# A token tower with a mixture of experts: exponentials moved behind the expert loop, and a last stage with its norm on ScalarE and its first product in split passes

## The diff under test

In the expert loop `gates`, `differences` and `gate_values` move from between the rounds to behind the loop, followed by one Silu of a single element on ScalarE. VectorE's register load and copy of the first weights are done one block ahead, behind hT. TensorE's register load moves behind the first product. The 16 zero blocks that fill the experts' tails are issued with every second block of four rounds, where they were issued with every block of two.

In the last stage the norm goes from VectorE to ScalarE, as scale and bias; GpSimd forms the bias. The gain and the bias of the norm are folded into the first product's weights and bias. That product is formed in three passes over parts of its two factors (high and low), where it was one product in f32; ScalarE copies out the high part and VectorE subtracts to get the low part.

```diff
@@ expert loop, SyncE
-                with sp.Fori(FILL_ROUND, FILL_ROUND + 2) as i:
+                with sp.Fori(FILL_ROUND, FILL_ROUND + 4) as i:
                     for t in units_of(i):
-                        rows_in_filling(t)
+                        rows_in(t)
+                        if t.q % 2:
+                            fill(4 * i + t.q // 2 - 4 * FILL_ROUND)
@@ expert loop, TensorE
                 def expert_block(a, b, c):
-                    if c:
-                        at = pe.value_load(TABLE[0:1, ds(c.u + FOFF, 1)], min_val=0, max_val=(E - 1) * DH)
                     if b:
...
                         last.then_inc(X.up_psum, 1)
+                    if c:
+                        at = pe.value_load(TABLE[0:1, ds(c.u + FOFF, 1)], min_val=0, max_val=(E - 1) * DH)
@@ expert loop, ScalarE
-                streamed(act, act_up, NBLK, 8, {}, {GATE_ROUND: gates})
+                streamed(act, act_up, NBLK, 8)
+                gates()
+                nc.scalar.activation(warm_out[:, :], warm_in[:, :], ACT.Silu)
@@ expert loop, VectorE
+                def first_weights(t):
+                    at = dve.value_load(TABLE[0:1, ds(t.u + EOFF, 1)], min_val=0, max_val=(E - 1) * EW)
+                    later(dve, X.eh_ready, t.u - 3)
+                    later(dve, X.yo_ready, t.u - 3)
+                    nc.vector.tensor_copy(w1_blk[t.q % 4], w1[:, ds(at, EW)]).then_inc(X.w1_ready, 1)
+
                 def expert_block(t, _, c):
                     if t:
-                        at = dve.value_load(TABLE[0:1, ds(t.u + EOFF, 1)], min_val=0, max_val=(E - 1) * EW)
-                        later(dve, X.eh_ready, t.u - 3)
-                        later(dve, X.yo_ready, t.u - 3)
-                        nc.vector.tensor_copy(w1_blk[t.q % 4], w1[:, ds(at, EW)]).then_inc(X.w1_ready, 1)
                         dve.wait_ge(X.xT_psum, t.u + 1)
...
                                                 lnb[:, 0:1], ALU.mult, ALU.add).then_inc(X.hT_ready, 1)
+                        if not isinstance(t.u, int) or t.u + 1 < NBLK:
+                            first_weights(Unit(t.u + 1, t.n, (t.q + 1) % 8))
...
+                first_weights(Unit(0, 0, 0))
                 skewed(dve, expert_block, NBLK, 8, {6: rest_counted, 10: lambda: table(2)},
-                       {GATE_ROUND - 1: differences, FIRST_ROUNDS: gate_values})
+                       {FIRST_ROUNDS: lambda: dve.wait_ge(S.table_ready, 2)})
+                differences()
+                gate_values()
@@ last stage, GpSimd
                         nc.gpsimd.tensor_tensor(rs3[:, :], ve3[:, :], minus_half[0:CH, 0:4], ALU.pow)\
-                            .then_inc(D.rs_ready, 1)
+                            .then_inc(D.pow_done, 1)
+                        pool.wait_ge(D.pow_done, a.u + 1)
+                        nc.gpsimd.tensor_tensor(nm3[:, :], neg3[:, :], rs3[:, :], ALU.mult).then_inc(D.rs_ready, 1)
@@ last stage, VectorE
+                def rest_of(b):
+                    dve.wait_ge(D.fh_hi, b.u + 1)
+                    nc.vector.tensor_tensor(fhT2[1][:, :], psum[:, 0, 0:UT], fhT2[0][:, :].bitcast(fp32),
+                                            ALU.subtract).then_inc(D.fhT_ready, 1)
+
                 def mixture(a):
                     dve.wait_ge(y_here[a.q], 32 * (a.n + 1))
                     later(dve, D.rest_ready, a.u - 1)
+                    later(dve, D.fh_ready, a.u - 1)
...
+                    nc.vector.tensor_scalar(neg3[:, :], mv3[:, :, 0], -1.0, None, ALU.mult)
                     nc.vector.tensor_scalar(ve3[:, :], mv3[:, :, 1], EPS, None, ALU.add).then_inc(D.ve_ready, 1)
-
-                def norm(a):
-                    dve.wait_ge(D.rs_ready, a.u + 1)
-                    later(dve, D.fhT_psum, a.u)
-                    for j in range(4):
-                        last = nc.vector.tensor_scalar(fh[:, j, :], mo[a.q][:, j, :], mv3[:, j, 0:1],
-                                                       rs3[:, j:j + 1], ALU.subtract, ALU.mult)
-                    last.then_inc(D.fh_ready, 1)
...
                     if a:
                         step_begin(3 * a.u)
                         mixture(a)
-                        norm(a)
+                    if b: rest_of(b)
                     if c: final(c)
@@ last stage, TensorE
                         for k in range(NF):
-                            nc.tensor.matmul(psum[:, 1 + k, 0:UT], w_f1[:, k * 128:(k + 1) * 128], fhT,
-                                             start=True, stop=True).then_inc(D.up_psum, 1)
+                            o = psum[:, 1 + k, 0:UT]
+                            hi, lo = [v[:, k * 128:(k + 1) * 128] for v in w_f1r]
+                            nc.tensor.matmul(o, hi, fhT2[0][:, :], start=True, stop=False)
+                            nc.tensor.matmul(o, hi, fhT2[1][:, :], start=False, stop=False)
+                            nc.tensor.matmul(o, lo, fhT2[0][:, :], start=False, stop=True).then_inc(D.up_psum, 1)
@@ last stage, ScalarE
+                def norm(a):
+                    act.wait_ge(D.rs_ready, a.u + 1)
+                    later(act, D.fhT_psum, a.u)
+                    for j in range(4):
+                        last = nc.scalar.activation(fh[:, j, :], mo[a.q][:, j, :], ACT.Identity,
+                                                    scale=rs3[:, j:j + 1], bias=nm3[:, j:j + 1])
+                    last.then_inc(D.fh_ready, 1)
...
-                        nc.scalar.activation(fhT, psum[:, 0, 0:UT], ACT.Identity, scale=fg[:, 0:1],
-                                             bias=fbb[:, 0:1]).then_inc(D.fhT_ready, 1)
+                        nc.scalar.activation(fhT2[0][:, :], psum[:, 0, 0:UT], ACT.Copy).then_inc(D.fh_hi, 1)
                         later(act, D.rest_ready, b.u)
                         nc.scalar.activation(h_st, Hb[:, ds(4 * F * b.u, 4 * F)], ACT.Copy)\
                             .then_inc(D.h_ready, 1)
+                    if a: norm(a)
+                    if b:
                         for k in range(NF):
                             act.wait_ge(D.up_psum, 4 * b.u + k + 1)
```

More of the change, by code:

```diff
@@ L150, in audio_tower @@
     SURE = -((FULL_UNITS * 8 * CH - E * (BLK - 1)) // -BLK)
-    FIRST_ROUNDS = (SURE - 2) // 8
-    NFIRST = 8 * FIRST_ROUNDS + 2
+    FIRST_ROUNDS = (SURE - 3) // 8
+    NFIRST = 8 * FIRST_ROUNDS + 3
     FILL_ROUND = 2
-    GATE_ROUND = 4
     x_slots = nc.dram_tensor("x_slots", (SLOTS, F + 1), fp32, kind="Internal").ap()
@@ L224, in audio_tower @@
         rs3 = sb("rs3", [CH, 4])
+        neg3 = sb("neg3", [CH, 4])
+        nm3 = sb("nm3", [CH, 4])
         ve8 = sb("ve8", [CH, 8])
@@ L236, in audio_tower @@
         LG = sb("LG", [CH, NCH * E])
-        ARENA = 31496
+        ARENA = 31480
         arena_at = nc.sbuf_base
@@ L417, in audio_tower @@
         fh = take(CH, 4, F)
-        fhT = take(128, UT)
+        fhT2 = take_pair("fhT", [128, UT])
+        w_f1r = take_pair("w_f1r", [128, DH])
+        w_f1s = take(128, DH)
         FH = take(128, NF, UT)
@@ L596, in fill @@
                     sp.dma_start(x_slots[ds(to, BLK), :], zero_src[:, :]).then_inc(S.tails_filled, 16)
-                def rows_in_filling(t):
-                    rows_in(t)
-                    fill(t.u - 8 * FILL_ROUND)
                 def all_written():
@@ L622, in _ @@
                 sp.wait_ge(S.tail_ready, 1)
-                with sp.Fori(FILL_ROUND, FILL_ROUND + 2) as i:
+                with sp.Fori(FILL_ROUND, FILL_ROUND + 4) as i:
                     for t in units_of(i):
-                        rows_in_filling(t)
-                with sp.Fori(FILL_ROUND + 2, FIRST_ROUNDS) as i:
+                        rows_in(t)
+                        if t.q % 2:
+                            fill(4 * i + t.q // 2 - 4 * FILL_ROUND)
+                with sp.Fori(FILL_ROUND + 4, FIRST_ROUNDS) as i:
                     for t in units_of(i):
@@ L1719, in gate_values @@
                     V.tensor_tensor(VAL[:, 1, :], e2, VAL[:, 0, :], ALU.mult)
-                    dve.wait_ge(S.table_ready, 2)
                 dve.wait_ge(S.late_load, 16 * 5)
@@ L1745, in audio_tower @@
         names = ("y0 y1 h_ready mixed ve_ready rs_ready fh_ready fhT_psum fhT_ready "
-                 "up_psum up_used down_psum rest_ready out_ready st0 st1 own dve_own")
+                 "up_psum up_used down_psum rest_ready out_ready st0 st1 own dve_own pow_done fh_hi w_parts bias_parts")
         D = namedtuple("D", names)(*[sem("d_" + n) for n in names.split()])
@@ L1781, in body @@
                         pool.wait_ge(D.ve_ready, a.u + 1)
+                        later(pool, D.fh_ready, a.u)
                         nc.gpsimd.tensor_tensor(rs3[:, :], ve3[:, :], minus_half[0:CH, 0:4], ALU.pow)\
-                            .then_inc(D.rs_ready, 1)
+                            .then_inc(D.pow_done, 1)
+                        pool.wait_ge(D.pow_done, a.u + 1)
```

(22 more changed lines are left out.)

## The program it belongs to

```python
h = layer_norm(x, ln_in_g, ln_in_b)
gate = softmax((h @ router_w + router_b) / TEMP)
vals, idx = top_k(gate, 2)
...
eh = silu(einsum('bsd,edh->ebsh', h, ew1) + eb1)      # 128 -> 512, per expert
ey = einsum('ebsh,ehd->ebsd', eh, ew2) + eb2          # 512 -> 128
mix = einsum('bse,ebsd->bsd', comb, ey)
shared = (silu(h @ sw1 + sb1) @ sw2 + sb2) * 0.25
moe_out = mix + shared
fh = layer_norm(moe_out, ff_ln_g, ff_ln_b)
ff_out = silu(fh @ ff_w1 + ff_b1) @ ff_w2 + ff_b2
return x + moe_out + ff_out
```

## Where the time went without the edit

| what | value |
|---|---|
| median of three executions | 1084.89 us |
| the profiled execution, its own time | 1082.48 us |
| its span in the profile | 1080.7 us |
| busy over the span: TensorE, VectorE, ScalarE, GpSimd | 934.5, 726.2, 506.0, 597.1 us |
| TensorE busy from 800 to 900 us (expert loop) | 95.47 us |
| exponentials in the loop, with the table loads around them | 679.73 to 683.54 us |
| last stage, first product (L1872), 16 units | 58.4 us |
| last stage, second product (L1864), 16 units | 59.7 us |
| last block of the expert loop, end on VectorE | 917.46 us |
| first mixture of the last stage, start | 928.93 us |

### One profiled run, no edit

The page is one execution under the profiler, slowest core; times in us unless marked ns, Lnnn a source line. Parts: engine busy times, 40 slices in busy tenths (PEclk is TensorE's granted clock), DMA queues, the critical chain, the costliest instruction groups (busy, mean ns, idle before and its releaser), DMA issues. The chain is left out here.

```text
span 1080.7 us, 22617 instructions
## 1 busy us (share of the span) xinstructions
PE 934.5 (86%) x6252; PEld 782.5 (72%) x6253; DVE 726.2 (67%) x2121; ACT 506.0 (47%) x1221; POOL 597.1 (55%) x633
## 2 busy tenths in 40 slices
PE   4698999999999999999873799899999998398887
PEld 3577877777777777777753698898889898166665
DVE  5366688788868878788774555454555554588884
ACT  3333554454545455453432354655565655144443
POOL 5534445777757767677746764455455555134442
PEclk9896999999989899998988899999999999699999
DMA  8300000110000100000076123222111221223331
GB/s 175 79 11 11 4 8 11 30 30 25 25 15 25 30 27 23 20 15 16 20 222 188 57 81 82 67 58 63 54 55 52 61 58 34 76 72 96 86 85 38
DMA packets 72050, 59.03 MB, mean 55 GB/s; under 512 B 19169, under 2 KB 61468, under 8 KB 71985
## 3 DMA queue, kind: packets, MB, share of 16 engines
q1 hardware_dynamic: 63440, 41.88, 15.0%
q0 software_dynamic: 8544, 16.34, 4.6%
HBM read 35.62 MB, written 23.81 MB: 55 GB/s over the span
## 5 line engine op out<-in xcount | busy, mean ns | idle before, releaser
L1319 POOL DMA_INDIRECT y_tokens<-arena x139 | 154.4, 1111 | 143.1 <-DVE arena L1703 108.2
L1143 ACT ACTIVATE arena<-psum,arena 128x128 f32<-128x128 f32 x556 | 157.1, 371 | 126.8 <-PE psum L944 125.5
L944 PE MATMUL psum<-arena 128*128 128x128 f32 x1112 | 156.4, 285 | 14.2 <-DVE arena L1698 4.5
L957 PE MATMUL psum<-arena 128*128 x1112 | 150.5, 278 | 7.9 <-ACT arena L1143 7.9
L944 PEld LDWEIGHTS psum<-arena 128*128 128x128 f32 x1112 | 137.3, 194 | 27.7 <-issue 15.1
L1286 POOL DMA_INDIRECT x_slots<-arena,idx x128 | 128.2, 1001 | 34.5 <-issue 33.9
L957 PEld LDWEIGHTS psum<-arena 128*128 128x128 f32 x1112 | 136.8, 194 | 11.4 <-issue 11.1
L1695 DVE COPY arena<-arena 128x644 f32 x139 | 69.3, 498 | 92.6 <-DVE arena L1703 79.4
L1409 DVE TENSOR_TENSOR_SCAN arena<-psum,arena 124x496 f32<-124x496 f32 x64 | 72.5, 1175 | 26.7 <-PE psum L775 26.7
L1703 DVE TENSOR_TENSOR arena<-psum,arena 128x128 f32<-128x128 f32 x139 | 40.5, 292 | 53.3 <-PE psum L957 50.9
L1891 ACT ACTIVATE arena<-psum,b_f 128x496 f32<-128x496 f32 x64 | 43.1, 673 | 59.2 <-PE psum L1872 59.2
(11 more groups left out here) (270 smaller groups left out, 2140.7 us busy)
## 6 DMA issues: line engine op xcount, KB each, us to landing
arena<-x_slots SPq DMA_DIRECT2D x139, 64.5 KB, 1.8
arena<-y_tokens SPq DMA_DIRECT2D x16, 448.0 KB
arena<-in_x SPq DMA_DIRECT2D x16, 256.0 KB, 3.1
out_tokens<-arena SPq DMA_DIRECT2D x16, 224.0 KB
y_tokens<-arena POOLq DMA_INDIRECT x139, 2.4
x_slots<-zero_src SPq DMA_DIRECT2D x33, 64.5 KB, 3.2
moe_all<-in_x SPq DMA_DIRECT2D x4, 512.0 KB, 7.3
x_slots<-arena,idx POOLq DMA_INDIRECT x128, 2.4
```

The lines of the kernel that those rows point to most:

```text
L944: last = nc.tensor.matmul(psum[:, 2 + b.q % 2, k * 128:(k + 1) * 128], w1_blk[b.q % 4][:, k * 128:(k + 1) * 128], hT[b.q % 2], start=True, ...
L957: last = nc.tensor.matmul(psum[:, 4 + c.q % 2, 0:F], EHT[c.q % 2][:, k * 128:(k + 1) * 128], w2[:, ds(at + k * F, F)], start=(k == 0), sto ...
L1143: last = nc.scalar.activation(EHT[t.q % 2][:, k * 128:(k + 1) * 128], psum[:, 2 + t.q % 2, k * 128:(k + 1) * 128], ACT.Silu, bias=w1_blk[t ...
L1319: nc.gpsimd.indirect_dma_start(out=y_tokens, out_offset=bass.IndirectOffsetOnAxis(ap=xb[t.q][:, F:F + 1].bitcast(i32), axis=0), in_=YO[t.q ...
```

## A guess before measuring

TensorE, nearly full, was taken to bound the expert loop, broken at round heads; a ring through the norm bounded the last stage. About 16 us plus 15 us made 31: 1084.9 becomes about 1053, range 1037 to 1068.

## Timing with the edit

The kernel now needs 3.9% less time.

The changed kernel takes 1037.84 us (median of four executions, 1035.14 to 1044.59) where the kernel before takes 1083.08 us with the runs beside it: a ratio of 0.9606, 95% interval 0.9528 to 0.9685. The profiled execution took 1044.59 us, its span is 1042.8 us against 1080.7 before.

What follows compares the result with a forecast made beforehand.

Steps and rivals of the forecast that it cites:

- 3 us for VectorE's reordering: Expert loop: taking VectorE's weight copy and register load off the wait for hT gains 3 us, VectorE being close to full.
- The table load, 1.1 us in each of 13 rounds: Expert loop: without the table load between rounds, the 13 rounds from round 4 lose 1.1 us each, about 14 us.
- The interruptions, 2 us: Expert loop: the 3.8 us interruption at 680 us goes with the exponentials moved to the end, worth about 2 us.
- 3 us given back at the end: Exponentials moved behind the expert loop stand between last block and last stage, costing about 3 us.
- The sum for the exponentials, 13 us net: Expert loop: about 14 us from table loads and 2 from the interruption, less about 3 given back at the end.
- The last stage, 15 us: Last stage: each of some 15 turns falls from 8.74 to about 7.7 us, one us each, 15 us together.
- The prediction went round by the norm: 7.7 us a turn: Last stage: ring of mixture and statistics 3.9, negation 0.2, power 1.0, GpSimd product 0.7, norm 1.65 and hand-overs, about 7.7 us.
- The rival that was named: Last stage: ScalarE's norm ahead of its Silus delays the second product, turns stay 8.7 us; 1075 us, within 2% (chance 0.17).

## Afterwards

### Why the prediction was right in direction and short in size

**The main cause.** The kernel got faster because two things no longer hold up TensorE in the expert loop, which lost 31.4 of its 308.3 us; a round of eight blocks late in the loop fell from 17.30 to 15.72 us. One is the table load at the head of 13 rounds, with the exponentials that brought it: with them at the end alone the loop lost 14.0 us, a late round 0.55. The other, the larger one, is the new order (VectorE's register load, which tells where the expert's weights lie, and its weight copy a block ahead; TensorE's register load behind its first product; the zero blocks issued more thinly): with all of the change but the exponentials the loop lost 18.1 us, a late round 0.79 (1.03 once the exponentials were gone). In the late rounds it is VectorE's order: its register load (0.62 us, 0.97 at a round head) and copy of the weights (0.50 us) stood in front of the block's hT, for which TensorE's first product waits, and done a block ahead they are off that path. With TensorE's own register load put back, a late round stayed at 15.73 us, so that move isn't the cause. VectorE's order wasn't tried alone; it is shown by what is left and by its timeline. The last stage gave 7.7 us more. The prediction was 1053 us for 1037.84. That this is inside its range, by less than a microsecond, is in part luck: the loop gave twice what was counted on and the last stage half, and two of four executions lay below the range.

**The step that failed: 3 us for VectorE's reordering.** The mechanism was named; the size of the new order was 17 to 18 us of the loop. At 0.79 to 1.03 us in each of 17 rounds VectorE's part is 13 to 17 us (an estimate from the late rounds); what the zero blocks gave in the first rounds stays open. The prediction held the term small because VectorE was "close to full", and a full engine would gain nothing from doing the same work in another order. It wasn't full. Two rows of VectorE in the kernel before, from 700 to 860 us (busy us, mean ns, idle us before and what ended it):

```profile
L1695 DVE COPY arena<-arena 128x644 f32 x72 | 35.8, 497 | 49.1 <-DVE arena L1703 43.7 <-issue 4.5 <-ACT arena L1143 0.9
...
L1703 DVE TENSOR_TENSOR arena<-psum,arena 128x128 f32<-128x128 f32 x73 | 21.3, 292 | 26.0 <-PE psum L957 24.7
```

VectorE was busy for 82.92 of the 160 us and stood in front of its weight copies for 49.1 more, but it also waited 24.7 us for TensorE's second product. In all blocks but one hT started as the copy ended and waited for nothing of TensorE's. So what counted was not how much VectorE did but what it did ahead of hT: after the change it does the same work for each block, and more blocks in the same time. That the rhythm breaks at the round head was seen rightly: 1.32 of the 1.58 us that a late round lost are in the three turns there. But 0.5 to 0.8 of these us are VectorE's and not the table load's.

**The table load, 1.1 us in each of 13 rounds.** Overstated. The whole excess at a round head was put down to the load, yet moving the exponentials gave 0.55 us a late round in the old order and 0.79 in the new (0.90 and 0.83 in the rounds between the 40th and the 72nd block); the rest of the head was VectorE's. Thirteen rounds come to 9 to 10.5 us (an estimate from the means of the rounds without an interruption) for 14. The Trainium skill (ScalarE: Activation LUTs, What ACT_TABLE_LOAD costs) gives about 1283 ns for the load and 2.66 us for a switch with its drain. The trace agrees with the first, 1283 ns in each of 13 loads, and not with the second: in the changed kernel, behind the loop, one activation ends at 890.76 us, the load for another table starts at 890.78 and the next activation at 892.07, so the switch took 1.31 us. And a round gained less than one load, since ScalarE stood idle for 0.75 us or more in most blocks of the kernel before.

**The interruptions, 2 us, and 3 us given back at the end.** The first was about right. Two rounds were interrupted, the one behind the exponentials (32nd to 40th block) and the one where the gate values were formed (72nd to 80th). Beyond what the rounds between them gained, moving the work to the end gave these two 3.3 us together; set against the same loop in the kernel with only the last stage changed it is 1.9 us, and in the new order 2.1. The second was wrong. At the end next to nothing is given back: last Silu to first mixture took 14.23 us before and 14.60 with only the exponentials moved. GpSimd's last scatter has to land in the same time: with and without the exponentials in front, the load of y starts 4.1 us behind the scatter's end, and the exponentials are done before it. The sum for the exponentials, 13 us net, came out right (14.0 alone, 13.2 on top of the order) because the loads were put too high by about as much as the price at the end, which is luck.

**The last stage, 15 us.** 7.7 came. The durations were right (norm 1.65 us, passes 0.22 to 0.23 us apart; the product on GpSimd 0.20 for an estimated 0.7), but a longer ring was overlooked. The prediction went round by the norm: 7.7 us a turn. The mixture also waits until GpSimd has read the buffer that it is about to write, and GpSimd does so in its two adds of 1.29 us, behind power and product: mixture and statistics 4.0, power 1.02, product 0.20, two adds 2.6 and hand-overs make the 8.3 us that late turns take. With one of the two adds left out (the last bias not added) the turn fell to 7.1 to 7.3 us and the stage from 144.1 to 131.5. The rival that was named, ScalarE's Silus holding up the second product, is there (1.35 to 1.43 us in each late turn of the changed kernel), but it doesn't set the turn, since the turn fell without any change to it.

**Why the norm had been slow on VectorE.** In the kernel before, four norms took 1.11 us in the first turn, with GpSimd idle, and 3.14 us in the later ones, beside GpSimd's two adds: 3.14 against their 1.26 + 1.27 and a bit. The Trainium skill (SBUF — State Buffer, Who interferes with whom) says that VectorE and GpSimd share a pair of ports as an exclusive lock and that ScalarE has its own. The traces fit it: on ScalarE the four norms take 1.65 us beside the same adds as without them. That the lock is the cause wasn't tried by itself.

### What to carry to other kernels

An engine that is 95% busy isn't yet the limit, and the engine in front of it isn't full because most of its time is taken. Look whether the engine in front starts on the other's signal or on the end of its own previous work; in the second case a reordering that takes work off its hand-over can pay, though the amount of work stays the same. Work that needs no result of this block (register loads, weight copies) belongs behind the block's hand-over, one block early. Before a share is taken from idle time, look at how many blocks were finished in the same time. Before a ring is called the new limit, follow every wait of its first instruction, the ones that guard a buffer's reuse too; here a lightly used engine closed a longer ring.

### What the runs showed of the hardware

In the kernel before a table load is issued in each of 13 rounds of the expert loop, though only Silu runs from one round to the next. With only the exponentials moved behind the loop no load is left in it, so it was there because that stretch of rounds was entered behind the exponentials. The Trainium skill (ScalarE activation tables: per-element evaluation and per-set limits, Table sets in the compiler and the runtime) says that table loads are placed per block; the traces fit that if a round of the hardware loop is such a block, which no run here shows.

With GpSimd's two adds put ahead of its power in the last stage, TensorE's second product took 5.42 us in some turns and 3.76 in others. Three of them, each with the first add that starts beside it:

```profile
947.59 3.76 PE L1888 MATMUL psum<-w_f,arena 128*124 128x128 f32 x32 [1.52 <-ACT arena L1931]
948.66 1.27 POOL L1795 TENSOR_TENSOR arena<-arena 124x512 f32<-124x512 f32 x1 [5.05 <-ACT arena L1923]
...
956.51 5.42 PE L1888 MATMUL psum<-w_f,arena 128*124 128x128 f32 x32 [1.60 <-ACT arena L1931]
957.67 1.26 POOL L1795 TENSOR_TENSOR arena<-arena 124x512 f32<-124x512 f32 x1 [5.13 <-ACT arena L1923]
...
965.51 3.76 PE L1888 MATMUL psum<-w_f,arena 128*124 128x128 f32 x32 [0.46 <-ACT arena L1931]
966.58 1.29 POOL L1795 TENSOR_TENSOR arena<-arena 124x512 f32<-124x512 f32 x1 [5.05 <-ACT arena L1923]
```

The granted clock was 0.72 of full from 956 to 962 us, so part of that time at the lower of its two levels, behind a wait of 1.60 us, and 1.00 from 948 to 952, behind one of 1.52; in the changed kernel TensorE waited 1.35 to 1.43 us at the same place in late turns, and from 930 to 1030 us its clock was 1.00. The slow product costs 1.7 us by itself, but it didn't lengthen the turn: from add to add it is 9.01 us over the fast product and 8.91 over the slow one, because the ring that sets that run's turn goes through GpSimd and ScalarE.
